# Splitting the weights, building the one-hots and halving the token rows: the same work dealt out differently between ScalarE, VectorE and GpSimd

**Profile.** How to read it: one execution, slowest core, us unless ns; L and a number is a source line. 1 busy time by engine, 2 the same in 40 slices (tenths; PEclk the granted TensorE clock), 3 DMA queues, 4 the chain that set the end, 5 groups by cost and what they waited for, 6 DMA issues and landing times. The chain is left out here.

```text
span 1980.1 us, 43135 instructions
## 1 busy us (share of the span) xinstructions
PE 1630.3 (82%) x14384; PEld 1272.2 (64%) x14385; DVE 1412.5 (71%) x4238; ACT 842.2 (43%) x1554; POOL 979.1 (49%) x1341
## 2 busy tenths in 40 slices
PE   2574999999994588888888888886177899999996
PEld 2463899999983355555555555553066799999985
DVE  6565554455559579999999999999767644444567
ACT  3553544444443334444444444443162344444432
POOL 1257444445422367777777777776003545444410
PEclk9986999999996799999999999999569999999998
DMA  9600222222326189889988988899142121212135
GB/s 187 207 1 22 65 88 95 94 95 95 95 81 194 48 231 223 229 231 226 225 218 233 231 226 221 226 233 225 32 181 97 28 64 64 64 64 64 53 118 154
DMA packets 208507, 273.67 MB, mean 138 GB/s; under 512 B 78896, under 2 KB 185904, under 8 KB 204016
## 3 DMA queue, kind: packets, MB, share of 16 engines
q1 hardware_dynamic: 191744, 226.00, 43.4%
q0 software_dynamic: 16624, 45.91, 7.5%
HBM read 149.70 MB, written 122.16 MB: 137 GB/s over the span
## 5 line engine op out<-in xcount | busy, mean ns | idle before, releaser
L464 PE MATMUL psum<-work,expert_weights 128*128 128x256 f16 x5280 | 628.9, 277 | 30.5 <-DVE work L888 24.1
L464 PEld LDWEIGHTS psum<-work,expert_weights 128*128 (+1 forms) x5280 | 523.7, 100 | 103.1 <-issue 14.0
L1210 PE MATMUL psum<-gate_weights,work 128*128 128x272 f16 (+1 forms) x3840 | 483.5, 271 | 10.8 <-POOL work L1449 6.9
L1210 PEld LDWEIGHTS psum<-gate_weights,work 128*128 128x128 f16 x3840 | 315.9, 99 | 126.2 <-issue 67.7
L886 DVE SCALAR_TENSOR_TENSOR work<-work,psum 128x512 f32<-128x512 f32 x220 | 151.1, 687 | 282.6 <-ACT work L657 282.4
L479 PE MATMUL psum<-expert_weights,work 128*128 (+1 forms) x2640 | 326.6, 274 | 7.7 <-DVE work L894 7.7
L1000 POOL DMA_INDIRECT work<-token_rows,tokens_of_slots x156 | 151.8, 973 | 278.7 <-PE psum L388 250.8
L664 ACT ACTIVATE work<-work 128x512 f16<-128x512 f32 x220 | 138.5, 630 | 331.6 <-DVE work L888 331.6
L479 PEld LDWEIGHTS psum<-expert_weights,work 128*128 128x128 f16 x2640 | 254.6, 98 | 37.2 <-issue 7.0
L894 DVE TENSOR_TENSOR work<-work 128x512 f16<-128x512 f32 x220 | 159.3, 724 | 166.8 <-ACT work L664 166.8
L1358 ACT ACTIVATE expert_weights<-psum 128x544 f32<-128x544 f32 x256 | 159.8, 624 | 202.7 <-PE psum L1243 202.7
(11 more groups left out here) (166 smaller groups left out, 1649.7 us busy)
## 6 DMA issues: line engine op xcount, KB each, us to landing
gates<-expert_weights SPq DMA_DIRECT2D x128, 576.0 KB, 6.4
expert_weights<-gates SPq DMA_DIRECT2D x128, 576.0 KB, 7.3
work<-expert_outputs SPq DMA_DIRECT2D x64, 256.0 KB, 3.1
expert_weights<-in_w SPq DMA_DIRECT2D x18, 512.0 KB, 10.8
split_weights<-expert_weights SPq DMA_DIRECT2D x18, 512.0 KB, 2.7
expert_weights<-split_weights SPq DMA_DIRECT2D x1, 9216.0 KB, 36.9
token_rows<-gate_weights SPq DMA_DIRECT2D x2, 4096.0 KB, 15.1
expert_weights<-in_W_a POOLq DMA_DIRECT2D x17, 256.0 KB, 4.7
```

The source lines that it names most:

```text
L464: last = pe.matmul(ps[:, h, c * ITEM:(c + 1) * ITEM], g.wf[:, bass.ds(wbase + off, P)], xt[par][:, lx, k], start=(i == 0), stop=(i == 5))
L1210: last = pe.matmul(out, left[:, l, k], right[r][:, k], start=(i == 0), stop=(i == 5))
```

**Old kernel.**

| | us |
|---|---|
| median of 3 runs (lowest to highest) | 1979.51 (1978.14 to 1980.5) |
| profiled execution, its own time | 1981.81 |
| its span | 1980.1 |
| TensorE busy in the span | 1630.3 (82%) |
| VectorE busy | 1412.5 (71%) |
| GpSimd busy | 979.1 (49%) |
| ScalarE busy | 842.2 (43%) |

**Computes.**

```
x = x + 0.5 * ffn(layernorm(x))
x = x + attn(layernorm(x))
x = x + 0.5 * ffn(layernorm(x))          # the same weights as the first

ffn(x):  shared = (silu(x @ sw1) * (x @ sw3)) @ sw2
         logits = x @ router_w.T + bias;  the two best of 8 experts, softmax over the two
         moe    = sum over the two of share * (silu(x @ w1[e]) * (x @ w3[e])) @ w2[e]
         return moe + shared              # w1, w3: 256x512, w2: 512x256
attn(x): rmsnorm; gates = softmax(h @ W_a.T); a linear recurrence over 512 steps; x + out @ W_out.T
```

**Patch.** Scaling moves from ScalarE to GpSimd: ScalarE writes a high half straight from the raw weights with the scale in the same instruction, one third of an expert at a time, placed between the halves of an item, and GpSimd scales the raw weights in place and then subtracts. The shared expert's thirds are spread over three items of the routing pass. The low half of the normalised rows goes from VectorE to GpSimd. All one-hots are made by VectorE: the token number moves into the lane one-hot, and the 16 tile one-hots of a chunk become one instruction with broadcast operands. GpSimd splits the six whole experts directly after the routing pass, issues the first two gathers, and then splits the pieces; the pieces are one item later and are loaded after all of the decoding.

```diff
--- before.py
+++ after.py
@@ -49,26 +48,21 @@
     pass
 
 
-def scale_weights(act, raw, parts):
-
-    n = len(parts) * PART
-    return act.activation(raw[:, 0:n], raw[:, 0:n], ACT.Copy, scale=WS)
-
-
-def split_weights_high(act, g, base, raw, parts):
-
-    for n, o_hi in enumerate(parts):
-        last = act.activation(g.wf[:, base + o_hi:base + o_hi + PART], raw[:, n * PART:(n + 1) * PART], ACT.Copy)
-    return last
-
-
-def split_weights_low(pool, g, base, raw, parts):
-
-    for n, o_hi in enumerate(parts):
-        w = base + o_hi
-        last = pool.tensor_tensor(g.wf[:, w + PART:w + 2 * PART], raw[:, n * PART:(n + 1) * PART],
-                                  g.wf[:, w:w + PART], ALU.subtract)
-    return last
+def split_weight_high(act, g, base, raw, n, o_hi):
+
+    return act.activation(g.wf[:, base + o_hi:base + o_hi + PART], raw[:, n * PART:(n + 1) * PART], ACT.Copy, scale=WS)
+
+
+def scale_weights(pool, raw, n, parts):
+
+    part = raw[:, n * PART:(n + parts) * PART]
+    return pool.tensor_scalar(part, part, WS, None, ALU.mult)
+
+
+def split_weight_low(pool, g, base, raw, n, o_hi):
+
+    w = base + o_hi
+    return pool.tensor_tensor(g.wf[:, w + PART:w + 2 * PART], raw[:, n * PART:(n + 1) * PART], g.wf[:, w:w + PART], ALU.subtract)
 
 
 ALL_PARTS = (O1H, O3H, O2H)
...
@@ -167,17 +161,19 @@
                                  op0=ALU.mult, op1=ALU.subtract).then_inc(self.rw_ok, 1)
         dve.tensor_scalar(g.nws, g.nw, WS, None, ALU.mult)
 
-    def shared_high(self, act):
+    def shared_high(self, act, n):
         g = self.g
         act.wait_ge(self.shared_in, 48)
-        scale_weights(act, staged(g, NE), ALL_PARTS).then_inc(self.scaled, 1)
-        act.wait_ge(self.scaled, 1)
-        split_weights_high(act, g, NE * WEXP, staged(g, NE), ALL_PARTS).then_inc(self.split_hi, 1)
-
-    def shared_low(self, pool):
+        split_weight_high(act, g, NE * WEXP, staged(g, NE), n, ALL_PARTS[n]).then_inc(self.split_hi, 1)
+
+    def shared_low(self, pool, n):
         g = self.g
-        pool.wait_ge(self.split_hi, 1)
-        split_weights_low(pool, g, NE * WEXP, staged(g, NE), ALL_PARTS).then_inc(self.split_lo, 1)
+        pool.wait_ge(self.split_hi, n + 1)
+        scale_weights(pool, staged(g, NE), n, 1).then_inc(self.scaled, 1)
+        pool.wait_ge(self.scaled, n + 1)
+        last = split_weight_low(pool, g, NE * WEXP, staged(g, NE), n, ALL_PARTS[n])
+        if n == len(ALL_PARTS) - 1:
+            last.then_inc(self.split_lo, 1)
 
 
 def tile_statistics(g, dve, t, stat):
...
@@ -343,13 +339,13 @@
         scatters = [2 * 16 * len(range(r, SPARSE, 2)) for r in range(2)]
 
 
-        piece = [w[:, 0:PART], g.late[:, 8192:8192 + PART]]
+        piece = [w[:, 3072:3072 + PART], g.late[:, 8192:8192 + PART]]
         n_whole, n_pieces = NE - KEPT, 3 * KEPT
         units = {item: [] for item in range(SHARED)}
         for n in range(n_whole):
             units[n].append(("expert", NE - 1 - n))
         for n in range(n_pieces):
-            units[7 + n // 2].append(("piece", n))
+            units[8 + n // 2].append(("piece", n))
         in_turn = [u for item in range(SHARED) for u in units[item]]
 
         def lows_with(u):
...
@@ -360,21 +356,18 @@
 
             kind, n = u
             if kind == "expert":
-                return in_turn.index(u), n * WEXP, staged(g, n), ALL_PARTS
-            return in_turn.index(u), (KEPT - 1 - n // 3) * WEXP, piece[n % 2], ALL_PARTS[n % 3:n % 3 + 1]
+                return n * WEXP, staged(g, n), ALL_PARTS
+            return (KEPT - 1 - n // 3) * WEXP, piece[n % 2], ALL_PARTS[n % 3:n % 3 + 1]
+
+        def highs_with(u):
+
+            return len(ALL_PARTS) + sum(len(unit(v)[2]) for v in in_turn[:in_turn.index(u) + 1])
 
         token_f = g.late[:, 9472:9472 + SLOT_TILES]
         owner, behind, place = (w[:, 3072 + n * SLOT_TILES:3072 + (n + 1) * SLOT_TILES] for n in range(3))
 
         rounds = [(r, r + ROUND) for r in range(0, TILES, ROUND)] if first else [(0, TILES)]
         items_of_round = SHARED // len(rounds)
-
-        def tile_one_hot(eng, c, n):
-
-            j = c * CHUNK + n
-            t = j % TILES
-            return eng.tensor_scalar(tile_hot[c % 2][:, n], g.lanes[:, 0:SLOT_TILES], slot_a[:, j:j + 1],
-                                     g.token[:, t:t + 1], ALU.is_equal, ALU.mult)
 
         block = ctx.enter_context(nc.Block())
 
...
@@ -428,8 +421,7 @@
 
             def tokens_of_slots(c):
 
-                pe.wait_ge(lanes_ok, c + 1)
-                pe.wait_ge(tiles_ok, c + 1)
+                pe.wait_ge(hots_ok, c + 1)
                 k, per_k = c * CHUNK // TILES, TILES // CHUNK
                 for n in range(CHUNK):
                     last = pe.matmul(rp[:, k * SLOT_TILES:(k + 1) * SLOT_TILES], lane_hot[c % 2][:, n], tile_hot[c % 2][:, n],
...
@@ -605,9 +597,9 @@
                 act.wait_ge(r_rows, n + 1)
                 act.activation(xn_part(n, 0), hid[par].rearrange("p (s d) -> p s d", s=2), ACT.Copy).then_inc(r_hi, 1)
 
-            def split(u):
-                n, base, raw, parts = unit(u)
-                if u[0] == "expert":
+            def split_high(u, n):
+                base, raw, parts = unit(u)
+                if n == 0 and u[0] == "expert":
                     act.wait_ge(g.raw_in[u[1]], 48)
                     if u[1] + 2 < NE:
 
...
@@ -615,14 +607,16 @@
                     elif u[1] + 1 == NE:
 
                         act.wait_ge(loading.split_lo, 1)
-                else:
+                elif n == 0:
                     act.wait_ge(piece_in[u[1] % 2], 48 + 16 * (u[1] // 2 + 1))
                     if u[1] % 3 == 0:
 
                         act.wait_ge(split_lo, lows_with(("expert", KEPT - 1 - u[1] // 3 + 2)))
-                scale_weights(act, raw, parts).then_inc(loading.scaled, 1)
-                act.wait_ge(loading.scaled, n + 2)
-                split_weights_high(act, g, base, raw, parts).then_inc(split_hi, 1)
+                split_weight_high(act, g, base, raw, n, parts[n]).then_inc(split_hi, 1)
+
+            def highs_of(item):
+
+                return [lambda u=u, n=n: split_high(u, n) for u in units[item] for n in range(len(unit(u)[2]))] if first else []
 
             if first:
                 act.wait_ge(loading.made, 1)
...
@@ -637,10 +631,8 @@
                     deviation(n // items_of_round + 1)
                 if n + 2 < SHARED:
                     row_high(n + 2, n % 2)
-                if first and n == SHARED // 2:
-                    loading.shared_high(act)
-                if first and n == SHARED - 1:
-                    split(in_turn[0])
+                if first and 0 <= n - SHARED // 2 < len(ALL_PARTS):
+                    loading.shared_high(act, n - SHARED // 2)
 
             def x_high(gi, par, last_up):
                 act.wait_ge(t_done, gi + 1)
...
@@ -663,13 +655,17 @@
                     act.wait_ge(dn_done, m - 3)
                 act.activation(hb[2 * par + h][:, 0].rearrange("p c t -> p (c t)"), hid[h], ACT.Copy).then_inc(h_hi, 1)
 
-            def item(gi, par, nxt, y_copy):
+            def item(gi, par, nxt, y_copy, weights=()):
+                between = list(weights) + [nothing] * (3 - len(weights))
                 half(gi, par, 0)
                 if nxt:
                     x_high(gi + 1, 1 - par, None if isinstance(gi, int) and gi == 0 else 2 * gi)
                 hid_high(gi, par, 0)
+                between[0]()
                 half(gi, par, 1)
+                between[1]()
                 hid_high(gi, par, 1)
+                between[2]()
                 y_copy()
 
             def y_stage(gi, par, n, first):
...
@@ -685,16 +681,12 @@
             nothing = lambda: None
             x_high(0, 0, None)
             for n in range(2):
-                item(n, n, True, nothing)
-                for u in units[n] if first and n else []:
-                    split(u)
+                item(n, n, True, nothing, highs_of(n))
             act.wait_ge(diff_ok, 1)
             act.activation(ediff, ediff, ACT.Exp).then_inc(e_ok, 1)
             if first:
                 for n in range(2, early):
-                    item(n, n % 2, True, nothing)
-                    for u in units[n]:
-                        split(u)
+                    item(n, n % 2, True, nothing, highs_of(n))
             else:
                 with act.Fori(1, early // 2) as q:
                     item(2 * q, 0, True, nothing)
...
@@ -753,11 +745,6 @@
                                              g.mv[:, bass.ds(2 * t, 1)], g.rstd[:, bass.ds(t, 1)], ALU.subtract, ALU.mult)
                 last.then_inc(r_rows, 1)
 
-            def row_low(n, par):
-                dve.wait_ge(r_hi, n + 1)
-                dve.tensor_tensor(xn_part(n, 1), hid[par].rearrange("p (s d) -> p s d", s=2), xn_part(n, 0),
-                                  ALU.subtract).then_inc(r_lo, 1)
-
             variances(0)
             if first:
                 loading.copies(dve)
...
```

(67 more changed lines are left out.)

**Predicted.** The prediction took TensorE's item loop, and around the first routing what holds its feeders, to set the time; its terms summed to -18 us, giving 1961 us, 8 times in 10 between 1944 and 1977.

**Effect.** The kernel now needs 2.1% more time.

The changed kernel takes 2019.84 us (median of 4 runs, 2019.2 to 2021.94) against 1979.34 us: the ratio is 1.0207, with a 95% interval of 1.0189 to 1.0224. It is slower by about 40 us, outside the range of the prediction and on the other side.

The account below looks back on a forecast made before the run.

Parts of the forecast that it names:

- The stall before the last one-hots goes: First feed-forward: with one-hots off GpSimd, low halves follow their high halves and TensorE's 25.79 us stand nearly goes, about -24 us.
- ScalarE's lost scaling pass and the spread highs: ScalarE loses 2.76 us an expert; most of TensorE's 13.5 us of waits and the split before the first item go, about -13 us.
- GpSimd's subtractions hold VectorE: Subtractions now also fall beside the one-hots and hold VectorE (a low half took 4.58 us instead of 0.69), about +8 us.
- The loop of the routing pass: Both routing passes: low halves on GpSimd lengthen each 3.40 us turn by 0.5 us, seven turns, twice, +8 us.
- the shared weights in it: Routing pass: the shared weights' scaling and low halves put between on GpSimd cost some +3 us.
- One-hots growing on VectorE: VectorE's one-hots grow by about 1 us a chunk, eight chunks, half of it on the path, +4 us.
- -4 us won in the second part: The second routing no longer waits for GpSimd's one-hots, about -4 us.
- The slower outcome: VectorE's small one-hot and ranking instructions wait out GpSimd's, scaling included; 60 to 75 us weight split adds: about 1992 us, chance 0.12.

**Why the prediction was wrong.**

**The main cause.** The change made the kernel 40 us slower mainly because it put the scaling of the weights on GpSimd, as one instruction of 7.95 us an expert, into the stretch where VectorE ranks the tokens and builds the one-hots. Beside such an instruction VectorE's copies and one-hots do not finish before it ends and its two-input comparisons are stretched, and TensorE waits for VectorE. Two runs show it. With only the scaling of the eight routed experts back on ScalarE the kernel took 1981.58 us instead of 2019.84, so this move is worth 38.3 us. With the scalings and subtractions left on GpSimd but cut into pieces of 256 columns it took 1999.53 us, although GpSimd was then busy 155.3 us instead of 121.0 us before the first sparse item: half of the loss went, by cutting the length of an instruction alone. How the other half divides between the holding that the pieces still do and GpSimd's own added time was not measured apart; both are there, as sixteen lane one-hots took up to 8.73 us beside the pieces, and ScalarE now waited 24.7 us for GpSimd's low halves, which it did not in the changed kernel.

The Trainium skill, "SBUF — State Buffer", section "Who interferes with whom", describes GpSimd and VectorE as sharing one pair of ports: copies and scalar forms of VectorE in the modes that use both of its port pairs contend with GpSimd, and whoever issues first holds the shared pair for the whole instruction; VectorE instructions with two SBUF inputs contend with an instruction of GpSimd that reads SBUF. The trace agrees in which instructions suffer: a copy of eight columns took 6.55 us, to the end of the scaling beside it, and a comparison with two SBUF inputs 6.35 us, while the instructions that read PSUM kept their 0.69 us. The comparison was not held for the whole scaling, as it ended 1.39 us before it.

**The sum, step by step.**

- *The stall before the last one-hots goes, -24 us.* The 25.79 us wait did go as such. But TensorE's waits for one-hots were 33.7 us after the change, in three pieces, and 22.3 us even with the scaling back on ScalarE. Two of the three pieces there fall where GpSimd's subtractions run beside the one-hots (9.21 us for sixteen lane one-hots that take 3.65 us alone); the third, 6.42 us, came with GpSimd idle and is the time of VectorE's own one-hots. The old order kept GpSimd's long subtractions away from the one-hots; that protection was not priced, nor was the wait for VectorE's own. With the scaling and the low halves of the rows both put back the kernel took 1978.15 us, level with the kernel before, so the 24 us did not show in the time.
- *ScalarE's lost scaling pass and the spread highs, -13 us.* At the front it held: the first shared item began 3.3 us earlier. Behind it, the waits of TensorE for VectorE's gating work rose from 14.8 to 28.2 us instead of going, and were 15.7 us even with the scaling back on ScalarE.
- *GpSimd's subtractions hold VectorE, about +8 us.* This is the step that failed most. The mechanism was named, from a low half of 4.58 us, but it was sized for the subtractions alone; the scaling was nowhere in this term, though it makes 7.95 of the 14.3 us that an expert now costs GpSimd. In the stretch before the first sparse item VectorE was busy 155.6 us instead of 96.6 us, 59 us more with 13 instructions fewer, and the scaling alone, put back on ScalarE, gave 38.3 us.
- *The loop of the routing pass, +8 us, and the shared weights in it, +3 us.* The price of a turn was right, 3.90 us against 3.40 us. It was paid once, not twice: with the low halves of the rows back on VectorE the kernel took 2015.14 us, 4.7 us less, and the second routing pass was 4.1 us shorter. In the first part it cost nothing: the first shared item began at 72.44 us with them back and at 72.99 us in the change, both ahead of the 76.27 us of before, with the shared weights' work in that pass. Why the longer turn is hidden there was not shown.
- *One-hots growing on VectorE, +4 us, against -4 us won in the second part.* A chunk grew by 1.33 us (4.93 against 3.60 us), a little more than the 1 us forecast. The gain against it did not come: the second part lost 4.5 us between its first item and its tokens of slots. Before the change TensorE waited there 10.1 us, in two waits, for GpSimd's one-hots; after it, 9.0 us in two waits for VectorE's. The wait was there to be won, but TensorE then stood for another engine.

The slower outcome was named, with this mechanism and with the scaling in it, but at 1992 us and a chance of 0.12, and it was left out of the sum. The row that carried it, a VectorE instruction stretched from 0.69 to 4.58 us beside GpSimd, deserved to be applied to every VectorE instruction of the stretch that does not read PSUM, with the length of the new GpSimd instruction as its bound.

**What to carry to other kernels.**

Before moving elementwise work to GpSimd, list what VectorE does in the same stretch and price each of those instructions that does not read PSUM at up to the length of the GpSimd instruction beside it, not at its own. For every wait that the move removes, ask also which engine TensorE will wait for next. If the work must go there, keep each instruction short, and put long ones where VectorE reads PSUM or has nothing on the path. Idle time of GpSimd in a profile is no proof that work put there is free.

**What was not expected of the hardware.**

Short scalings held VectorE far less than one long one did: sixteen lane one-hots took 4.45 us beside twelve scalings of 256 columns, nearly the 3.65 us that they take alone, and 8.73 us beside twelve subtractions of the same width. Before the change VectorE's twenty one-hots of a chunk took 3.60 us beside GpSimd's own one-hots of about 0.7 us each, no longer than the sixteen of the changed kernel take alone. Cutting has a price of its own: the scaling of an expert, 7.95 us in one instruction, took 9.98 to 12.32 us in twelve.
